# A graph layer's edge placement: one-hots of the degrees in 16 bits, engines' shares moved, 445 columns by product

**Profiler page.** The page is one execution under the profiler, slowest core; times in us unless marked ns, Lnnn a source line. Parts: engine busy times, 40 slices in busy tenths (PEclk is TensorE's granted clock), DMA queues, the critical chain, the costliest instruction groups (busy, mean ns, idle before and its releaser), DMA issues. The chain is left out here.

```text
span 4466.5 us, 75271 instructions
## 1 busy us (share of the span) xinstructions
PE 3743.6 (84%) x12655; PEld 1909.2 (43%) x12656; DVE 2719.8 (61%) x5222; ACT 2140.8 (48%) x5813; POOL 3006.1 (67%) x3107
## 2 busy tenths in 40 slices
PE   4677997778888887899999999799899999689993
PEld 2354443445444454233333333234343444356662
DVE  9898886444444444566666666466666666654444
ACT  6367997444444443444444444354545454323231
POOL 2577775777777776777777777577777777444441
PEclk8788998898999999999999999999999999889996
DMA  2001002444444443677777777577777787611115
GB/s 84 1 1 59 0 0 67 124 128 131 129 131 127 132 126 114 196 221 220 222 219 220 219 222 218 174 220 222 221 221 220 221 257 220 197 44 62 59 60 191
DMA packets 274240, 658.94 MB, mean 148 GB/s; under 512 B 62155, under 2 KB 116362, under 8 KB 274156
## 3 DMA queue, kind: packets, MB, share of 16 engines
q0 software_dynamic: 191264, 556.55, 42.6%
q1 hardware_dynamic: 72096, 90.33, 5.9%
q10 hardware_dynamic: 10796, 11.14, 0.7%
HBM read 592.93 MB, written 65.78 MB: 147 GB/s over the span
## 5 line engine op out<-in xcount | busy, mean ns | idle before, releaser
L1389 POOL DMA_INDIRECT sb_work<-feats,sb_index x2424 | 2322.5, 958 | 825.1 <-issue 675.4
L1475 PE MATMUL bank<-sb_work 128*128 128x512 f32 (+1 forms) x4848 | 2087.4, 552 | 283.9 <-DMA sb_work<-feats,sb_index 237.3
L1414 DVE TENSOR_TENSOR sb_acc<-sb_acc,bank 128x512 f32 (+1 forms) x2424 | 1447.7, 597 | 1090.5 <-PE bank L1475 724.7
L1475 PEld LDWEIGHTS bank<-sb_work 128*128 128x128 f32 x4848 | 850.6, 196 | 1333.1 <-DVE sb_acc L1414 626.8
L1522 ACT ACTIVATE sb_work<-sb_iota,sb_slot_row 128x128 f32<-128x128 f32 x2424 | 770.1, 388 | 273.4 <-PE bank L1475 265.0
L1506 ACT ACTIVATE sb_index<-sb_slot_dst 128x8 int32 (+1 forms) x306 | 61.1, 202 | 1057.3 <-PE bank L1475 1047.3
L936 POOL DMA_INDIRECT slots<-sb_work x410 | 406.4, 991 | 130.0 <-issue 121.9
L1209 PE MATMUL bank<-sb_wts,sb_stage 128*128 128x512 f32 (+1 forms) x1176 | 451.4, 527 | 2.2 <-ACT sb_stage L1178 2.2
L1525 ACT ACTIVATE sb_work<-sb_work,sb_ones 128x512 f32<-128x512 f32 x606 | 437.4, 722 | 19.7
L905 PE MATMUL bank<-sb_work 128*128 128x440 f16 x1700 | 330.5, 351 | 27.2 <-ACT sb_work L855 14.4
L1209 PEld LDWEIGHTS bank<-sb_wts,sb_stage 128*128 128x128 f32 x1176 | 226.8, 193 | 202.7 <-issue 188.5
(11 more groups left out here) (296 smaller groups left out, 3042.7 us busy)
## 6 DMA issues: line engine op xcount, KB each, us to landing
sb_work<-feats,sb_index POOLq DMA_INDIRECT x2424, 3.6
feats<-sb_acc SPq DMA_DIRECT2D x98, 256.0 KB, 3.7
sb_work<-results SPq DMA_DIRECT2D x6, 1792.0 KB, 17.6
slots<-sb_work POOLq DMA_INDIRECT x410, 2.1
feats<-sb_acc SPq DMA_DIRECT2D x1, 6272.0 KB, 21.8
resid<-sb_mixing SPq DMA_DIRECT2D x49, 128.0 KB, 2.4
sb_stage<-resid SPq DMA_DIRECT2D x49, 128.0 KB
y_rows<-sb_wts SPq DMA_DIRECT2D x49, 128.0 KB
```

Source lines behind the costliest of these rows:

```text
L1389: pool.indirect_dma_start(out=self.ring[:, s, 0:self.width], out_offset=None, in_=k.feats[self.layer][:, :], in_offset=bass.IndirectOffset ...
L1414: dve.tensor_tensor(k.acc[:, bass.ds(t, 1), 0:self.width], k.acc[:, bass.ds(t, 1), 0:self.width], k.bank[j % self.BANKS][:, 0:self.width]. ...
L1475: pe.matmul(k.bank[j % self.BANKS][:, 0:self.width], self.hot[:, j, :], self.ring[:, j, 0:self.width], start=True, stop=True).then_inc(sel ...
```

**Old kernel.**

| | before |
|---|---|
| median time | 4470.58 us |
| time of the profiled execution | 4468.22 us |
| its span | 4466.5 us |
| PE busy | 3743.6 us (84%) |
| DVE busy | 2719.8 us (61%) |
| ACT busy | 2140.8 us (48%) |
| POOL busy | 3006.1 us (67%) |
| scatter on POOL (L936), 410 indirect DMAs | 406.4 us busy |
| products of the placement on PE (L905), 1700 matmuls | 330.5 us busy |
| stretch 185 to 371 us (degrees): DVE, ACT, PE busy | 181.24, 121.03, 130.73 us; granted clock 0.83 |
| stretch 393 to 738 us (products): PE, ACT, DVE busy | 330.30, 313.69, 288.53 us; granted clock 0.99 |

**Reference program.**

```python
deg = segment_sum(ones_like(row), row, num_segments=n_nodes)   # edges and self loops of each node
dinv = rsqrt(deg)
norm = dinv[row] * dinv[col]
msg = h[col] * norm[:, None]
out = segment_sum(msg, row, num_segments=n_nodes)              # once for each of three layers
```

**Modification.**

- The low one-hot of the degrees is made from 16-bit operands: the edge's low number is kept as float16, the numbers 0 to 127 are spread by ScalarE over 34 columns each in SBUF (three pieces), and the one-hot is laid out with the column innermost; TensorE reads its weights with a step of 34 elements. The high one-hot is made first.
- ScalarE makes 24 of the 34 loop columns of a pair in place of 18.
- The masks of even and odd tiles are made in the load stage (two instructions) and not in the ranking (five).
- Steps between the ranking and the degrees are reordered, and ScalarE and the numbers wait for an earlier signal.
- In the product stage ScalarE builds 4 of 5 high one-hots and VectorE the fifth; the weighing of the own rows moves from VectorE to ScalarE.
- 445 columns go by product (89 batches) and 390 are scattered (before 425 and 410).

```diff
-BY_PRODUCT = 425
+BY_PRODUCT = 445
-BY_ACT = 18
+BY_ACT = 24
+LOW_PARTS = ((0, 60), (60, 111), (111, P))
...
+        link(dve.scalar_tensor_tensor(out=k.even_tile, in0=key, scalar=2.0 * TILES, in1=equal, op0=ALU.is_lt, op1=ALU.is_gt))
+        link(dve.scalar_tensor_tensor(out=k.odd_tile, in0=key, scalar=2.0 * TILES, in1=equal, op0=ALU.is_lt, op1=ALU.mult))
...
-        link(dve.tensor_copy(tmp, key))
-        link(dve.tensor_scalar(tmp, tmp, 1, None, ALU.bitwise_and))
-        link(dve.tensor_copy(odd, tmp))
-        link(dve.scalar_tensor_tensor(out=first, in0=key, scalar=2.0 * TILES, in1=odd, op0=ALU.is_lt, op1=ALU.is_gt))
-        link(dve.scalar_tensor_tensor(out=second, in0=key, scalar=2.0 * TILES, in1=odd, op0=ALU.is_lt, op1=ALU.mult))
...
-            for c in range(B):
+            for c in range(B - 1):
                 ins = act.activation(self.far[s][:, c, :], k.iota16[0:EP, 0:P], ACT.Abs, scale=-1.0,
                                      bias=self.few_act[s][:, 0, c:c + 1])
...
+        def weigh(t):
+
+            one = k.acc[:, bass.ds(t, 1), 0:D].rearrange("p a n -> p (a n)")
+            act.activation(one, one, ACT.Copy, scale=k.own[:, bass.ds(t, 1)]).then_inc(k.s_own, 1)
...
-                chunk_c, v2_c, part_c = (self.few_dve[s][:, a, c:c + 1] for a in range(3))
+                chunk_c, v2_c, part_c, v1_c = (self.few_dve[s][:, a, c:c + 1] for a in range(4))
+                if c == B - 1:
+                    dve.tensor_scalar(self.stat[s][:, c, 0, :], k.iota16[0:EP, 0:P], part_c, v1_c, ALU.is_equal, ALU.mult)
...
+    def spread_numbers(self, act):
+        for numbers, (at, end) in zip(self.low_numbers, LOW_PARTS):
+            row = self.k.iota[:, at:end].rearrange("p (n a) -> p n a", a=1).to_broadcast([P, end - at, DEG])
+            act.activation(numbers, row, ACT.Copy).then_inc(self.s_deg, 1)
...
-        for hot, of, width in ((self.lo_hot, self.lo, P), (self.hi_hot, self.hi, TILES)):
-            row = self.numbers[:, 0:width].rearrange("p (a n) -> p a n", a=1).to_broadcast([EP, end - at, width])
-            column = of[:, at:end].rearrange("p (c a) -> p c a", a=1).to_broadcast([EP, end - at, width])
-            dve.tensor_tensor(hot[b][:, 0:end - at, 0:width], row, column, ALU.is_equal).then_inc(self.s_hot, 1)
+        row = self.numbers[:, 0:TILES].rearrange("p (a n) -> p a n", a=1).to_broadcast([EP, n, TILES])
+        column = self.hi[:, at:end].rearrange("p (c a) -> p c a", a=1).to_broadcast([EP, n, TILES])
+        dve.tensor_tensor(self.hi_hot[b][:, 0:n, 0:TILES], row, column, ALU.is_equal).then_inc(self.s_hot, 1)
+        for part, (first, last) in enumerate(LOW_PARTS):
+            if i == 0:
+                dve.wait_ge(self.s_deg, part + 2)
+            column = self.k.low16[:, at:end].rearrange("p (a c) -> p a c", a=1).to_broadcast([EP, last - first, n])
+            dve.tensor_tensor(self.lo_hot[b][:, first:last, 0:n], self.low_numbers[part][:, :, 0:n], column, ALU.is_equal
+                              ).then_inc(self.s_hot, 1)
...
-            mm = pe.matmul(self.k.bank[4][:, 0:2 * TILES], self.lo_hot[b][:, c, :], self.hi_hot[b][:, c, :],
+            mm = pe.matmul(self.k.bank[4][:, 0:2 * TILES], self.lo_hot[b][:, :, c], self.hi_hot[b][:, c, :],
```

More of the change, by code:

```diff
@@ L145, in allocate @@
     k.edge += [k.work[0:EP, TILES * P + i * EC:TILES * P + (i + 1) * EC] for i in range(5)]
+    k.even_tile, k.odd_tile = (k.edge[7].bitcast(U16)[:, i * EC:(i + 1) * EC] for i in range(2))
     k.feats = [nc.dram_tensor(f"feats{i}", (TILES * P, w), F32, kind="Internal").ap()
@@ L161, in allocate @@
     k.loop = k.work[:, hots:hots + EC]
+    k.low16 = k.edge[11].bitcast(F16)[:, 0:EC]
     k.fixed = k.work[:, hots + EC:TILES * P + 3 * EC]
@@ L235, in vector @@
         dve.memset(k.edge[8].bitcast(I32)[:, FULL:EC], 0).then_inc(s_pad, 1)
-        hi, lo, key = k.edge[10], k.edge[11], k.slot_row[:, 0:EC]
+        hi, lo, key = k.edge[10], k.low16, k.slot_row[:, 0:EC]
         equal, packed = k.edge[1], k.edge[6].bitcast(I32)
@@ L427, in _ @@
             act.wait_ge(ranking.s_empty, 16)
-            act.wait_ge(k.s_spotted, 4)
+            act.wait_ge(k.s_spotted, 1)
+            act.wait_ge(k.context.s_negated, 2)
             act.activation(placing.numbers, k.iota[:, :], ACT.Copy).then_inc(placing.s_deg, 1)
+            placing.spread_numbers(act)
             for i in range(PAIRS):
@@ L521, in rank_edges @@
     mask += [k.edge[8].bitcast(F16)[:, i * EC:(i + 1) * EC] for i in range(2)]
-    zeros = k.edge[7].bitcast(F16)[:, 0:EC]
-    first, second = (k.edge[7].bitcast(U16)[:, i * EC:(i + 1) * EC] for i in range(2))
-    odd = k.stage[:, 512:512 + EC]
+    zeros = k.stage[:, 512:512 + wide].bitcast(F16)[:, 0:EC]
     diag = [k.stage[:, 256 * i:256 * i + 256].bitcast(F16).rearrange("p (a n) -> p a n", a=4) for i in range(2)]
@@ L657, in vector @@
         dve.wait_ge(context.s_preset, 1)
-        link(dve.copy_predicated(pos, first, count[0]))
-        link(dve.copy_predicated(pos, second, count[1]))
+        link(dve.copy_predicated(pos, k.even_tile, count[0]))
+        link(dve.copy_predicated(pos, k.odd_tile, count[1]))
         last = slice(EC - BY_PRODUCT, EC)
@@ L671, in vector @@
         dve.sem_inc(k.s_spotted, 1)
+        dve.wait_ge(s_cmp, 1)
+        link(dve.tensor_scalar(coli.bitcast(I32), k.bank[4][0:TILES, 0:1], GRP * P - 1.0, None, ALU.add))
+        link(dve.tensor_scalar(coli.bitcast(I32), coli.bitcast(I32), SHIFT + GRP.bit_length() - 1, None,
+                               ALU.logical_shift_right))
+        link(dve.tensor_copy(colg, coli.bitcast(I32)))
+        dve.sem_inc(s_tab, 1)
         link(dve.tensor_scalar(whole[:, last], packed[:, last], 10, None, ALU.logical_shift_right))
@@ L676, in vector @@
         link(dve.tensor_copy(low[:, last], few[:, last]))
+        dve.wait_ge(s_cmp, 2)
+        link(dve.tensor_tensor(cole, colg, k.bank[4][0:TILES, 2:3], ALU.add))
+        link(dve.tensor_scalar(behind, k.iota16[0:TILES, 0:GROUPS], cole, None, ALU.is_ge))
+        dve.sem_inc(s_tab, 1)
         link(dve.tensor_scalar(evenf[:, 0:TILES], k.iota[0:1, 0:TILES], float(UNROLL), float(UNROLL * LAG),
@@ L683, in vector @@
         link(dve.tensor_copy(k.even[:, :], evenf[:, 64:65]))
[L684 to L693, removed]
+        link(dve.tensor_scalar(k.loop, hi, float(LOOP), None, ALU.is_ge))
+        link(dve.scalar_tensor_tensor(out=hi, in0=k.loop, scalar=-float(LOOP), in1=hi, op0=ALU.mult, op1=ALU.add))
         dve.wait_ge(s_look, 2)
@@ L698, in vector @@
         dve.sem_inc(k.s_spotted, 1)
-        link(dve.tensor_scalar(k.loop, hi, float(LOOP), None, ALU.is_ge))
-        link(dve.scalar_tensor_tensor(out=hi, in0=k.loop, scalar=-float(LOOP), in1=hi, op0=ALU.mult, op1=ALU.add))
     def scalar(act):
@@ L802 @@
     BATCH = 5
-    COLS = 41
+    COLS = 39
     def __init__(self, k):
@@ L807, in __init__ @@
         B = self.BATCH
-        self.hi, self.lo = k.edge[10], k.edge[11]
-        self.numbers = k.bank[5][:, 0:P]
+        self.hi = k.edge[10]
+        homes = (k.stage[:, 0:1024], k.slot_dst[:, :].bitcast(F32), k.stats[:, :, :].rearrange("p t a -> p (t a)"))
+        self.low_numbers = [home.bitcast(F16)[:, 0:(end - at) * DEG].rearrange("p (n c) -> p n c", c=DEG)
+                            for home, (at, end) in zip(homes, LOW_PARTS)]
+        self.numbers = k.bank[7][:, 0:P]
         self.s_scaled = k.sem("place_scaled")
         self.spot_packed = k.wts[0:EP, 5 * EC:7 * EC].bitcast(I32).rearrange("p (a c) -> p a c", a=2)
-        self.for_dve = k.wts[0:EP, 0:3 * EC].rearrange("p (a c) -> p a c", a=3)
+        self.for_dve = k.wts[0:EP, 0:4 * EC].rearrange("p (a c) -> p a c", a=4)
         self.for_act = k.wts[0:EP, 2 * EC:5 * EC].rearrange("p (a c) -> p a c", a=3)
         hots = k.work[0:EP, 0:DEG * (P + 2 * TILES)].bitcast(F16)
-        self.lo_hot = [hots[:, b * DEG * P:(b + 1) * DEG * P].rearrange("p (c n) -> p c n", c=DEG) for b in range(2)]
+        self.lo_hot = [hots[:, b * DEG * P:(b + 1) * DEG * P].rearrange("p (n c) -> p n c", c=DEG) for b in range(2)]
         hots = hots[:, 2 * DEG * P:]
@@ L833, in __init__ @@
         self.far = [far[:, b * B * P:(b + 1) * B * P].rearrange("p (c n) -> p c n", c=B) for b in range(2)]
-        small = k.wts[0:EP, 7 * EC:7 * EC + 4 * 3 * B]
-        few = [small[:, i * 3 * B:(i + 1) * 3 * B].rearrange("p (a c) -> p a c", a=3) for i in range(4)]
-        self.few_act, self.few_dve = few[0:2], few[2:4]
+        small = k.wts[0:EP, 7 * EC:7 * EC + 14 * B]
+        self.few_act = [small[:, i * 3 * B:(i + 1) * 3 * B].rearrange("p (a c) -> p a c", a=3) for i in range(2)]
+        self.few_dve = [small[:, (6 + 4 * i) * B:(10 + 4 * i) * B].rearrange("p (a c) -> p a c", a=4) for i in range(2)]
         self.s_fa, self.s_fd, self.s_far, self.s_v1, self.s_v2, self.s_slots = (
@@ L857, in batch @@
             ins.then_inc(self.s_v1, 1)
-        self.over(act, BY_PRODUCT // B, batch)
+        def weigh(t):
```

(42 more changed lines are left out.)

**Outcome.** New time over old: 0.9939, so faster.

The changed kernel takes 4441.67 us (median of 4 runs, 4441.54 to 4443.92) against 4470.59 us for the kernel before in the same comparison: ratio 0.9939, 95% interval 0.9927 to 0.9951, so 28.9 us faster. The profiled execution has a span of 4439.8 us.

A forecast was written before the change was run, and what follows sets the result against it. VectorE through the degree stage, then the products, were taken to set the time up to layer 1's first gather. Terms -30 - 2 + 2, about -30 us, gave 4441 us, range 4430 to 4461.

The forecast's parts named there:

- -30 us from the degree stage: Degree stage: each pair of tiles gains about 1.2 us from 7.45 us, so 25 pairs gain 30 us.
- -2 us from the steps ahead of it: Before the degree stage: reorder hides a 3.24 us wait, masks in the load add about 2 us; net -2 us.
- +2 us from the products: Product stage: batches go at TensorE's 7.72 us per two, so 89 take 344 us where 85 took 342.
- The low one-hot was estimated at 2.4 us a pair: Degree stage, VectorE: 16-bit operands bring the low one-hot from 4.68 us to some 2.4 us a pair.
- ScalarE becomes the limit at 6.2 us a pair: Degree stage: VectorE needs about 5 us a pair; ScalarE, at 4.82 us plus six loop columns, needs 6.2 us.
- TensorE's strided weights: Degree stage: reading weights with a step could take some of the 30 us gain.
- The way to end slower: Degree stage: strided weights double TensorE's low one-hot time, exceeding 7.45 us a pair; kernel 4482 us; slower given 0.05.
- The scatter stays just off the path: Scatter beside degrees and products: 20 columns shorter, with 32.81 us to spare, it does not set the time.

**Why the prediction was right, and where it was not.**

**The time.** Forecast were 4441 us in a range of 4430 to 4461; measured were 4441.67 us. The forecast was a sum: -30 us from the degree stage, -2 us from the steps ahead of it, +2 us from the products. They came out as -32.8, -1.5 and +5.6 us; 0.3 us more was lost between the degrees and the products, and the first gather came 28.4 us earlier. The total is closer than its terms, and that is luck: the degree stage gave 2.8 us more than was forecast and the products cost 3.6 us more.

**Main cause.** The degree stage became 32.8 us shorter, mostly because VectorE builds the low one-hot from 16-bit numbers in SBUF, and the twenty columns moved from the scatter to TensorE let this show in the time. With this one operand read again from 32-bit numbers in PSUM, a pair of tiles took 7.11 us instead of 6.1, the stage 177.4 us instead of 155.1, and the kernel 4463.54 us instead of 4441.67, so 21.9 us of the gain hang on it. The other 10.5 us of the stage come from the rest of the change there, and which part gives them was not tried by itself.

The low one-hot was estimated at 2.4 us a pair with no row to show the two-source form; it is 2.47 us, 4352 elements in pieces of which the largest moves 2040 elements in 1.21 us. That the size came out so well is partly luck. The estimate scaled up an instruction of 880 elements in 465 ns, but its neighbour of 128 elements took 344 ns in the kernel before, so most of the 465 ns does not grow with the elements. The Trainium skill, in "VectorE: DVE Perf Modes", section "What auto-detection actually checks", states that the engine takes its doubled rate if every tensor is 16-bit with step 1. The trace agrees: the one-hot is laid out with the column innermost, where both inputs and the output are 16-bit with step 1. The three pieces with the 32-bit operand in PSUM took 4.81 us. PSUM and the step of 0, which that operand also had, are not needed for the slow rate, as a row of the kernel before shows, with both 32-bit inputs in SBUF at step 1:

```profile
8.48 1.03 DVE L250 TENSOR_TENSOR sb_wts<-sb_work 128x835 f32<-128x835 int32 x1
```

This is 1.03 us for 835 elements, where 2040 elements of 16 bits took 1.21 us. What 16-bit operands with a step of 0 would have cost is not shown.

**ScalarE becomes the limit at 6.2 us a pair.** Right: it is 6.1 us and ScalarE never idles in the stage. Giving ScalarE 18 loop columns a pair in place of 24, with all else as changed, brought 5.16 us a pair, a degree stage of 131.1 us and 4422.84 us. So the shift of loop columns to ScalarE, part of this change, works against it: as VectorE was relieved by 2.2 us a pair through the 16-bit operands, it no longer needed relief. The products' gain of 21.3 us could show in the time only because the scatter took 18.7 us less in that run too (see the last section).

**TensorE's strided weights.** They do cost: 34 matmuls with their weights took 2.19 us, where the same 34 with weights side by side took 1.69 us at their quickest before, both at a granted clock of 1.00 (2.4 GHz). It does not matter, because TensorE waits for ScalarE. The way to end slower, in which the strided weights bring TensorE past 7.45 us a pair, did not come: a pair took 6.1 us.

**Ahead of the degree stage, -2 us.** Right, -1.5 us. The two masks of even and odd tiles, now made in the load stage, added 2.3 us to VectorE's path. The five instructions they replace had run while TensorE and GpSimd were still at work on the last group of tiles, so without them VectorE waits there 6.07 us for TensorE, where it had waited for nothing, and 1.9 us of the loss stays. Hiding the wait for the table, 3.24 us before and 0.44 us after, more than pays for it. VectorE's rows of the two places after:

```profile
164.75 0.59 DVE L655 TENSOR_TENSOR sb_wts<-bank,sb_wts 128x418 f32<-128x418 f32 x1 [6.07 <-PE bank L755]
...
181.44 1.24 DVE L698 TENSOR_SCALAR sb_work<-bank 1x440 f32<-1x440 f32 x2 [0.44 <-PE bank L784]
```

**The products, the step that failed in size.** Forecast was that with a fifth less work for ScalarE the batches go at TensorE's own 3.86 us and that 89 batches take 2 us more than 85 did. They took 5.6 us more: 350.5/89 = 3.94 us a batch, and 3.9 us in the steady middle. TensorE did not reach its own pace, because the forecast left VectorE out, which got the fifth high one-hot. Before, ScalarE's last one-hot of a batch came after VectorE's from the third batch on; in the changed kernel VectorE's last one-hot came 0.24 to 0.84 us after ScalarE's in each of the 87 batches from the third on. Even the 3.86 us was not quite TensorE's own pace: within a batch a matmul starts every 0.187 us, which makes 3.74 us for twenty. Rows of one batch, from the timelines of VectorE (DVE), ScalarE (ACT) and TensorE's weight loads (PEld) in the changed kernel:

```profile
404.11 3.53 PEld L909 LDWEIGHTS bank<-sb_work 128*128 128x128 f16 x20 [0.20 <-issue]
...
404.60 0.34 DVE L889 COPY sb_wts<-sb_wts 128x20 f32 x1 [0.61 <-PE bank L909]
...
405.83 0.59 DVE L896 TENSOR_SCALAR sb_work<-sb_iota,sb_wts 128x880 f16<-128x880 f16 x1
406.11 1.65 ACT L857 ACTIVATE sb_work<-sb_work,sb_wts 128x128 f16<-128x128 f32 x4
...
408.06 0.44 DVE L896 TENSOR_SCALAR sb_work<-sb_iota,sb_wts 128x880 f16<-128x880 f16 x1
...
408.61 3.48 PEld L909 LDWEIGHTS bank<-sb_work 128*128 128x128 f16 x20 [0.97 <-ACT sb_work L857]
```

VectorE waits until TensorE has left one of the two buffers, builds from 404.60 to 408.50 us, and TensorE's next load of weights follows at 408.61 us; ScalarE, which the bracket names, was through with its part at 407.8 us. Here VectorE takes 3.9 us, as some instructions are drawn out (0.59 us for 0.44). A batch without such instructions (526.11 to 529.54 us) takes VectorE 3.4 us, but even there it starts only when TensorE has let go of the buffer and ends last, and TensorE's load comes 0.12 us later. The drawn-out instructions go with the scatter: in the changed kernel after 420 us, all 24 of the 880-wide ones that began 0.5 to 0.7 us after a scatter DMA took over 0.5 us, and in the run with the 32-bit operand, whose scatter ended early, none of the 55 behind its end did. The new shares are still right: with the old ones, five of five high one-hots on ScalarE and the weighing on VectorE, the products took 360.6 us and the kernel 4450.86 us.

**The scatter stays just off the path, with 32.81 us to spare.** The outcome was right, and the reason given for it was wrong. The 32.81 us is GpSimd's idle time before the first gather, of which the decoding behind the products is part; the real slack, the wait of the slots' load for ScalarE after the last scatter had landed, was 20.6 us. A degree stage shortened by 32.8 us alone would have run past it. With 425 columns by product and 410 scattered, all else as changed, VectorE stood 42.77 us for the slots and the kernel took 4466.94 us, no different from before within the interval. So the 445 columns, which the forecast booked as a cost of batches that eat what the better rate gives, are the second half of the gain: 25 us of it need them. And the scatter also grew slower, 1.35 us a column where it had been 1.31 us, which the forecast did not see. In the changed kernel some 2 us are left to it, an estimate: in the run with 410 scattered columns VectorE went on 5.3 us after the last scatter began, and here it goes on 7.5 us after.

**What to carry to other kernels.**

When two engines share out a job and one of them gets its start moved forward, look for the other's real slack, between its last landing and what consumes it, and move the split in the same change; here the faster stage without the new split brought nothing that could be told from noise. When one engine is relieved by a better instruction, take back the relief given to it in other ways: six loop columns a pair returned to VectorE were worth 18.8 us. When work moves from one engine to another, check whether the second now ends last: it did here in the products. A total that comes out right says little about its terms, so lay the landmarks of both traces side by side.

**What the runs showed of the hardware.**

A scatter DMA of GpSimd that begins while VectorE runs an instruction with two inputs in SBUF is held off until that instruction is through. In the changed kernel a DMA begun 0.12 to 0.2 us after the start of the first piece of the low one-hot took 1.85 to 1.94 us, one begun at 0.48 us 1.56 us, one at 0.81 us 1.24 us: all end 2.05 us after that start, that is some 0.93 us after the next piece took over at 1.12 us. The next piece, which also has two inputs in SBUF, no longer holds it. With that operand read from PSUM, the 86 DMAs that began within the low one-hot took 0.96 to 0.98 us, wherever they began. It is not the width that does it, as the kernel before shows, where a loop one-hot with both inputs in SBUF, one of them 32-bit by the code, had the same effect:

```profile
206.36 0.98 DVE L972 TENSOR_TENSOR sb_work<-sb_work 128x784 f16<-128x784 f16 x1
...
206.46 1.72 POOL L936 DMA_INDIRECT slots<-sb_work  x1 [0.30 <-issue]
```

In that kernel five DMAs that began within 0.01 us of the start of such a loop one-hot were not held (0.97 us), and VectorE's instruction took 1.01 us in place of 0.98.

The Trainium skill, in "SBUF — State Buffer", section "Who interferes with whom", states that a VectorE instruction with two SBUF inputs contends with a GpSimd instruction that reads SBUF. The traces agree, and show that the indirect DMA of this scatter belongs to those that are held.

What it costs depends on how the two rhythms fall together. Four DMAs take 4 x 1.27 = 5.08 us. A pair of 6.1 us holds four and one hold-off of 0.9 us; 22 of the 102 DMAs between 186 and 338 us were drawn out to over 1.2 us, and all 102 together took 20.3 us more than 0.97 us each. A pair of 5.16 us, with ScalarE at 18 loop columns, is nearly as long as four DMAs, and they fall such that one begins 1.08 us after the low one-hot, when the next piece is about to take over: 2 of 100 were drawn out between 186 and 317 us, and all took 2.7 us more. Over the whole scatter of 390 DMAs the excess is 23.4 us in one kernel and 4.8 us in the other, and this difference, 18.6 us, is what the scatter gained (526.2 against 507.5 us). So the same three pieces of the low one-hot cost the scatter much in one kernel and little in the other. That the rhythms fall this way by locking to one another was read from the starts and not tried by itself.
